# Small-head attention: two heads at a time on 64-row halves, trials reordered over three banks

## What was changed

Two heads now share the 128 partitions: head x of a pair has its 48 parts in rows 64x to 64x+47 and its maxima in row 64x+48, so scores and trials are products of 49 and 48 rows in the lower or upper half. A slot of scores is a pair of heads in two banks, with one exponential over both; the diagonal mask of the scores becomes four products of 64 rows. The mask of a diagonal trial stays one product of 128 rows. Scores have two pairs of banks, trials and turned outputs share three, the output has one. The weighing comes two tile steps behind instead of one, in two pieces of columns, and the trials are asked for in a fixed order (`pieces`, `own_at`, `next_at`) in place of a computed share. In layer 2 the null key is repeated, loaded once for all heads, and takes one product pair per half. `read_trial` keeps one `tensor_reduce` per trial on VectorE. The maxima now travel in four DMAs per half instead of one.

```diff
-        self.q_sb = [s.sb(f"{tag}_q{i}", [P, terms, 2, G, GRP], self.part) for i in range(2)]
-        self.k_sb = [s.sb(f"{tag}_k{i}", [P, terms, G, SEQ + 32 * self.null], self.part) for i in range(2)]
+        self.q_sb = [s.sb(f"{tag}_q{i}", [P, J, 2, GRP], BF16) for i in range(2)]
+        self.k_sb = [s.sb(f"{tag}_k{i}", [P, J, SEQ + self.first_key], BF16) for i in range(2)]
...
-    LAG, E_RING = (1, 3) if h.small else (3, 6)
+    LAG, E_RING, BANKS, DELAY = 2, 4, 3, 2
...
-    slots = [(st, g) for st, (_, t) in enumerate(steps) for g in range(1 if t == NULL else G)]
+    slots = [(st, j) for st, (_, t) in enumerate(steps) for j in range(1 if t == NULL else J)]
...
-        trials += [("max", g, t, part) for g in range(G) for t in range(half * HT, (half + 1) * HT) for part in range(half + 1)]
+    pieces = (((3, 0), (0, 0), (1, 0), (2, 0)), ((7, 0), (7, 1), (6, 0), (5, 0), (4, 0), (5, 1), (4, 1), (6, 1)))
+        trials += [("max", j, t, part) for t, part in pieces[half] for j in range(J)]
...
-        ps = [s.ps(f"{tag}_ps{i}", [P, GRP]) for i in range(RING)]
-        pm = [s.ps(f"{tag}_pm{i}", [P, GRP]) for i in range(RING)]
-        po = [s.ps(f"{tag}_po{i}", [P, GRP]) for i in range(2)]
+        pairs = [s.ps(f"{tag}_pair{i}", [P, 2, GRP]) for i in range(2)]
+        banks = [s.ps(f"{tag}_bank{i}", [P, GRP]) for i in range(BANKS)]
+        po = s.ps(f"{tag}_po", [P, GRP])
...
-                dst = q[b][max_row:max_row + 1, max_term, half, :, :].rearrange("o g n -> o (g n)")
-                sp.dma_start(dst.bitcast(h.moved), max_rows[half][:, :].bitcast(h.moved)).then_inc(max_in[half], 16)
+                for x in range(2):
+                    for j in range(J):
+                        at = (x * J + j) * HT
+                        dst = q[b][64 * x + MAX_ROW:64 * x + MAX_ROW + 1, j, half, :]
+                        sp.dma_start(dst, max_rows[half][at:at + HT, :]).then_inc(max_in[half], 16)
...
-                    ins = nc.tensor.matmul(bank[:, 0:hi - lo], lhs, k[b][0:lead, 0, g, lo:hi], start=True, stop=not diag)
-                    if diag:
-                        ins = nc.tensor.matmul(bank[:, t * P - lo:hi - lo], ident_b[:, :], above_b[:, :], start=False, stop=True)
+                    ins = nc.tensor.matmul(bank[:, 0:hi - lo], q[b][rows, j, t // HT, t % HT * P:(t % HT + 1) * P],
+                                           k[b][rows, j, KEYS + lo:KEYS + hi], start=True, stop=not on_diagonal(m))
+                    if on_diagonal(m):
+                        ins = nc.tensor.matmul(bank[:, hi - lo - P:hi - lo], above_b[:, 0, :], above_b[:, 1, :], start=False, stop=True)
...
+                    for x in range(2):
+                        rows = head_rows(x, ROWS)
+                        ins = nc.tensor.matmul(pair[:, x, lo:], k[b][rows, j, KEYS + t * P:KEYS + (t + 1) * P], q[b][rows, j, half, lo:],
+                                               start=True, stop=not diag)
+                    for half_of in range(2) if diag else ():
+                        for x in range(2):
+                            rows = head_rows(x, 64)
+                            ins = nc.tensor.matmul(pair[:, x, lo:lo + P], halves_b[rows, 0, half_of, :], halves_b[rows, 1, half_of, :],
+                                                   start=False, stop=half_of == 1)
...
-                    nc.scalar.activation(e[st % E_RING][:, g, lo:], ps[n % RING][:, lo:], ACT.Exp, scale=scale).then_inc(exp_done, 1)
+                        nc.scalar.activation(e[e_at[st]][:, 2 * j:2 * j + 2, lo:], got[:, :, lo:], ACT.Exp, scale=scale).then_inc(exp_done, 1)
...
-                    nc.vector.tensor_reduce(out=dst, in_=bank[:, 0:hi], op=ALU.max, axis=AX.X, negate=True).then_inc(trial_read, 1)
+                    ins = nc.vector.tensor_reduce(out=to[:, x, j, t % HT:t % HT + 1], in_=bank[:, 0:hi - lo], op=ALU.max, axis=AX.X, negate=True)
```

More of the change, by code:

```diff
@@ L1003 @@
 class Heads:
+    G, J, OUT_ROWS = 4, 2, 32
+    MAX_ROW = 48
     def __init__(self, nc, tag, width, null):
         self.tag, self.width, self.null = tag, width, null
[L1008 to L1014, removed]
@@ L1576, in stage_attend @@
     NS = len(steps)
-    H0 = sum(1 for half, _ in steps if half == 0)
-    slots = [(st, g) for st, (_, t) in enumerate(steps) for g in range(1 if t == NULL else G)]
+    H0 = NS - sum(half for half, _ in steps)
+    slots = [(st, j) for st, (_, t) in enumerate(steps) for j in range(1 if t == NULL else J)]
     NSLOT = len(slots)
-    slot_end = [max(n for n, (s_, _) in enumerate(slots) if s_ == st) + 1 for st in range(NS)]
-    trials = [] if h.small else [("project", x, part) for part in range(2) for x in "qk"]
@@ new lines, in stage_attend @@
+    body_at = {}
+    for n in range(NSLOT):
+        body_at[n] = [one for m in own_at.get(n, ()) if m not in turn_at for one in singles("own", m)]
+        body_at[n] += [one for m in next_at.get(n, ()) for one in singles("next", m)]
+        body_at[n] += [("own", m, 0) for m in own_at.get(n, ()) if m in turn_at]
+        body_at[n] += [("out", 0, 0)] * (n == own_out) + [("late", 1, 0)] * (n == late_out)
+    body = [one for n in range(NSLOT) for one in body_at[n]]
+    last_body = [one for one in body if one[0] != "next"] + [("late", 1, 0)]
@@ new lines, in stage_attend @@
+    B = len(body)
+    HALF_1 = next(m for m in range(NT) if trials[m][0] == "max" and trials[m][2] >= HT)
+    LAST_A = max(n for n, (st, _) in enumerate(slots) if steps[st] == (1, HT - 1))
+    LAST_MAX = max(m for m in range(NT) if trials[m][0] == "max")
+    assert any(LAST_MAX in ms for ms in own_at.values())
+    P0 = next(at for at, one in enumerate(body) if one[0] == "next")
+    M0 = B - P0
+    place = {is_last: {one: at for at, one in reversed(list(enumerate(of)))} for is_last, of in ((False, body), (True, last_body))}
@@ new lines, in stage_attend @@
+    short = [trials.index(("max", 1, t, t // HT)) for t in (0, 4)]
+    shifts = [at for at, one in enumerate(body) if one[0] == "next" and one[1] in short and one[2] == 0][:-B % BANKS]
+    bank_of = {one: (at + sum(at >= x for x in shifts)) % BANKS for at, one in enumerate(body)}
+    taken = [bank_of[one] for one in body]
+    user_before = {False: [next(x for x in range(at - 1, at - B - 1, -1) if taken[x] == taken[at]) for at in range(B)]}
+    last_taken = [bank_of[one] for one in last_body]
@@ new lines, in stage_attend @@
+    user_before[True] = [next(x for x in range(at - 1, at - B - 1, -1) if (last_taken if x >= 0 else taken)[x] == last_taken[at])
+                         for at in range(len(last_body))]
+    FIRST = 9 + next(at for at, one in enumerate(body) if one[0] == "next" and one[1] == turn_at[0])
+    waiting = [("early", at) for at in range(FIRST, B)] + body
+    normal = {one: n for n in range(NSLOT) for one in body_at[n]}
+    first_at = {}
+    for n in range(NSLOT):
+        first_at[n] = []
+        while waiting and len(first_at[n]) < 5 and normal.get(waiting[0], 0) <= n:
+            first_at[n].append(waiting.pop(0))
@@ new lines, in stage_attend, with done_at @@
+    assert not waiting
+    def done_at(of, half, is_last):
+        return max((place[is_last and kind == "own"][kind, m, 1] - (B if kind == "next" else 0))
+                   for kind, items in (("own", own_at), ("next", next_at)) for ms in items.values() for m in ms if m in asked
+                   and (trials[m][1] if trials[m][0] == "null" else trials[m][2] // HT) == half)
+    tiled = [st for st in range(NS) if steps[st][1] != NULL]
+    e_at = {st: n % E_RING for n, st in enumerate(tiled)}
@@ new lines, in stage_attend, with first_query, trial_keys @@
+    e_at.update({st: E_RING + half for st, (half, t) in enumerate(steps) if t == NULL})
+    step_before = [next(m - NS if m >= st else m for m in (*range(st - 1, -1, -1), *range(NS - 1, st - 1, -1)) if e_at[m] == e_at[st])
+                   for st in range(NS)]
+    def first_query(st):
+        half, t = steps[st]
+        return 0 if t == NULL else max(0, t * P - half * GRP)
+    def trial_keys(m):
+        _, _, t, part = trials[m]
+        return part * GRP, min((part + 1) * GRP, (t + 1) * P)
@@ new lines, in stage_attend @@
+        neg_max = [s.sb(f"{tag}_neg_max{half}", [P, 2, J, HT]) for half in range(2)]
+        neg_max_left = s.sb(f"{tag}_neg_max_left", [P, 2, J, HT])
+        max_rows = [s.sb(f"{tag}_max_rows{half}", [G * HT, P], BF16) for half in range(2)]
+        out_sb = s.sb(f"{tag}_out", [P, 2, GRP])
+        inverse = s.sb(f"{tag}_inverse", [P, 2, HT, G])
+        above = s.sb(f"{tag}_above", [P, P])
+        above_b = s.sb(f"{tag}_above_b", [P, 2, P], BF16)
+        halves = s.sb(f"{tag}_halves", [P, 2, 2, P])
@@ L1635, in stage_attend @@
[L1635 to L1638, removed]
-        block = s.block()
[L1640 to L1646, removed]
@@ L1647, in stage_attend @@
-        NP = len(pieces)
-        piece_at = {slot_end[H0 + LAG] + (0 if h.small else 1): (0,)}
```

(157 more changed lines are left out.)

529 lines of the change are left out of this document (175 added, 354 removed).

## The computation

```python
# layer 2 (a2): a null key and null value ahead of 1024 keys, rotary halves
scores = einsum('bhqd,bhkd->bhqk', qs, ks_full) * sem_scale + einsum('bhqd,bhkd->bhqk', qg, kg_full) * geo_scale
scores = where(mask, scores, NEG)            # causal, the null key always seen
probs = softmax(scores)
out = einsum('bhqk,bhkd->bhqd', probs, v_full)
# layer 3 (a3): no null key
scores = einsum('bhqd,bhkd->bhqk', Q, K) / D_HEAD ** 0.5
probs = softmax(scores + causal)
```

## Baseline

| what | value |
|---|---|
| time, median of 3 runs | 2299.45 us (2298.76 to 2304.55) |
| time of the profiled execution | 2304.71 us |
| its span in the profile | 2303.1 us |
| PE busy | 1954.1 us (85%) |
| DVE busy | 1590.8 us (69%) |
| ACT busy | 1152.6 us (50%) |
| POOL busy | 761.9 us (33%) |
| mean granted TensorE clock | 0.915 |

### Its profile

One profiled execution on the slowest core, in us unless ns is written; L12 is line 12 of the kernel. 1 busy time (PEld: TensorE's weight loads), 2 busy tenths in 40 slices (PEclk: granted clock), 3 DMA queues, 4 the chain that ended last, 5 costly groups with the idle time before them and its releaser, 6 DMA issues. The chain is left out here.

```text
span 2303.1 us, 39037 instructions
## 1 busy us (share of the span) xinstructions
PE 1954.1 (85%) x12097; PEld 1216.2 (53%) x12097; DVE 1590.8 (69%) x3396; ACT 1152.6 (50%) x2099; POOL 761.9 (33%) x500
## 2 busy tenths in 40 slices
PE   6699999569999999999624369999986599998998
PEld 4267777336666666666412233444445334443776
DVE  5969999545555656565488667676737577774898
ACT  1055555236666666666412123666653246666554
POOL 0347776325565555555300020000014200000665
PEclk9999999779999999999857667999998689999999
DMA  1056666100000000000000041101032500110664
GB/s 41 0 128 145 151 144 144 42 3 1 3 2 2 0 2 2 0 2 0 11 0 0 9 140 19 30 17 24 14 67 48 145 15 15 28 28 2 154 150 104
DMA packets 56434, 105.48 MB, mean 46 GB/s; under 512 B 10132, under 2 KB 38324, under 8 KB 49192
## 3 DMA queue, kind: packets, MB, share of 16 engines
q1 hardware_dynamic: 55640, 103.76, 19.7%
q10 hardware_dynamic: 720, 0.79, 0.1%
HBM read 89.90 MB, written 14.55 MB: 45 GB/s over the span
## 5 line engine op out<-in xcount | busy, mean ns | idle before, releaser
L1306 POOL TENSOR_TENSOR a_e_lo_sb<-a_e_sb,a_e_hi_sb 128x1024 fp32r<-128x1024 f32 x192 | 351.5, 1835 | 325.6 <-ACT a_e_hi_sb L1448 323.8
L1989 ACT ACTIVATE a_e_sb<-a_ps 128x512 f32<-128x512 f32 (+3 forms) x784 | 343.9, 495 | 220.7 <-PE a_ps L1877 122.7
L2061 DVE TENSOR_REDUCE a_neg_max_sb<-a_pm 128x1 f32<-128x512 f32 (+3 forms) x768 | 382.1, 551 | 100.8 <-PE a_pm L1838 65.7
L989 POOL TENSOR_TENSOR e_hidden_sb<-e_prod_sb,e_share_sb 128x512 f32<-128x512 f32 x224 | 336.5, 1522 | 158.6 <-DVE e_prod_sb L953 124.4
L1836 PE MATMUL a_pm<-a_k_sb,a_q_sb 96*128 96x512 bf16 (+3 forms) x768 | 256.2, 351 | 26.5 <-DMA a_k_sb<-a_k_parts 22.4
L962 DVE TENSOR_TENSOR e_hid_lo_sb<-e_hidden_sb,e_hid_hi_sb 128x512 fp32r<-128x512 f32 x224 | 268.3, 1200 | 0.1
L1874 PE MATMUL a_ps<-a_q_sb,a_k_sb 97*128 97x512 bf16 (+3 forms) x768 | 246.1, 333 | 5.9 <-ACT a_e_sb L1989 5.4
L1463 ACT ACTIVATE a_e_sb<-a_ps 128x1024 f32<-128x1024 f32 x192 | 155.4, 809 | 174.8 <-PE a_ps L1359 174.8
L915 ACT ACTIVATE e_silu_sb<-e_pg 128x512 f32<-128x512 f32 x224 | 134.0, 598 | 197.5 <-PE e_pu L845 197.4
L1795 POOL COPY a_vv_sb<-a_v_sb 128x288 f32 (+1 forms) x16 | 7.1, 454 | 548.7 <-PE a_po L1905 478.8
L953 DVE TENSOR_TENSOR e_prod_sb<-e_pu,e_silu_sb 128x512 f32<-128x512 f32 x224 | 153.5, 685 | 26.0 <-ACT e_silu_sb L915 26.0
(11 more groups left out here) (332 smaller groups left out, 4003.7 us busy)
## 6 DMA issues: line engine op xcount, KB each, us to landing
e_share_sb<-e_shares SPq DMA_DIRECT2D x112, 512.0 KB, 6.3
e_gu_sb<-in_e_w SPq DMA_DIRECT2D x56, 128.0 KB, 5.4
a_q_parts<-a_q_part_sb SPq DMA_DIRECT2D x24, 256.0 KB, 3.3
a_q_sb<-a_q_parts SPq DMA_DIRECT2D x64, 96.0 KB, 3.1
e_dn_sb<-in_e_w SPq DMA_DIRECT2D x56, 64.0 KB, 6.0
a_k_parts<-a_k_part_sb SPq DMA_DIRECT2D x12, 256.2 KB, 4.0
a_k_sb<-a_k_parts SPq DMA_DIRECT2D x32, 96.1 KB, 3.3
a_k_parts<-a_k_part_sb SPq DMA_DIRECT2D x12, 256.0 KB, 3.7
```

What stands on the lines that cost most here:

```text
L989: nc.gpsimd.tensor_tensor(hidden[:, g, :], prod[g % 2][:, :], share[par][:, columns(g)], ALU.mult).then_inc(hidden_done, 1)
L1306: nc.gpsimd.tensor_tensor(e_lo[slot][:, :, lo:], e[slot][:, :, lo:], e_hi[slot][:, :, lo:].bitcast(F32), ALU.subtract).then_inc(e_split, 1)
L1989: nc.scalar.activation(e[st % E_RING][:, g, lo:], ps[n % RING][:, lo:], ACT.Exp, scale=scale).then_inc(exp_done, 1)
L2061: nc.vector.tensor_reduce(out=dst, in_=bank[:, 0:hi], op=ALU.max, axis=AX.X, negate=True).then_inc(trial_read, 1)
```

## Timing with the edit

The edit cost 5.4% of the run time.

The changed kernel takes 2424.0 us (median of 4 runs, 2419.56 to 2433.21) against 2300.19 us: a ratio of 1.0536 (95% interval 1.0518 to 1.0554), 124 us slower, where 2207 us was forecast.

What follows compares the result with a forecast made beforehand. TensorE was taken to bound both small attentions, VectorE being the next floor. Units save 8 x 5.3 + 8 x 6 = 90 us, less some 4 us: 2214 us, put at 2207 for spared waits, between 2155 and 2260.

Steps and rivals of the forecast that it cites:

- TensorE sets the pace: Both small attentions: TensorE busy 48.3 (layer 2) and 48.9 (layer 3) of 50 us, clock 1.00, VectorE and ScalarE less.
- two heads on 64-row halves take the time of one: Scores: pairs of 512 columns start every 0.23 us, as in layer 1; 18 fewer products take away 4 us per unit.
- have a 128-row mask between the two heads and keep their time: Diagonal trials were to save nothing; only trials off the diagonal (16 of 36) pair, for another 1.8 us per unit.
- the whole forecast gain of about 90 us: Eight units each of layers 3 and 2: 8 x 5.3 + 8 x 6 = 90 us, before some 4 us for filling and draining.
- the weighing stays as it is: In a unit of the small attentions, weighing, masks and VectorE maxima were to stay unchanged; no cost was counted.
- The size of a unit: With about 1 us of waits, a unit was to take about 28 us in layer 3 and 30 us in layer 2.
- if a TensorE with gaps is granted 0.66: Counter-case: 25 us of products become 38 us, 3 us more per unit than now, time near 2350 us; slower 0.08.

## Review

### Why the prediction was wrong

The main cause of the 124 us is one product: the causal mask of a diagonal trial, left at 128 rows between products of 48 rows. With that mask alone made of two 64-row products the kernel took 2299 us, 125 us less than the 2424 us of the change, and as long as before it. The 125 us hold the changes of tile shape that go, the masked trials that now run side by side, and a higher clock; how much each has is estimated, not measured.

- That TensorE sets the pace was right: it is busy 689 of the 712 us of the two small attentions.
- That two heads on 64-row halves take the time of one was right where no mask stands between them. Two unmasked trials or scores side by side start the next pair about 0.23 us later, as the 64-row pairs of layer 1 did in the kernel before.
- The step that failed said of the trials on the diagonal that they "have a 128-row mask between the two heads and keep their time". They do not: a masked trial of 384 columns went from 0.22 to 0.42 us, 0.10 us lost at each change between 64 and 128 rows. That is an estimate of 32 x 16 x 0.20 = 102 us, more than the whole forecast gain of about 90 us. With the trial mask as two 64-row products in the kernel before, where no heads are paired, the kernel took 2404 us, 102 us more, at an unchanged clock; the second mask product can be at most some 28 us of that.
- A second term was put at nothing: the prediction said that the weighing stays as it is. The change cuts it into two pieces of columns, 365 groups of eight products where there were 208, and each group begins and ends with a change of tile shape. That is an estimate of 38 us at full clock; no run puts the weighing back, so it is not shown as a cause.
- The size of a unit came out near the forecast once the masks had 64 rows, in part by luck: 29.4 us at full clock in layer 3, where 28 was forecast, against 34.2 us in the change and 33.5 before. The masked trials then run side by side as well, which the forecast did not count (ten products of 512 columns at 0.23 us, 2.3 us a unit), and the weighing in two pieces takes about as much away again (38 us over 16 units, 2.4 us a unit); both are estimates.
- How it could come out slower was named, at too low a price: "if a TensorE with gaps is granted 0.66", 2350 us, chance 0.08. The clock of the two stages fell from 0.95 and 0.94 to 0.79 and 0.81, time at 1.2 GHz went from 66 to 286 us, and by half of that the clock cost up to 110 us. But the profile shows no such gaps: it has TensorE busy 49 of 50 us at 1.2 GHz. In the profile a trial's busy time of 0.32 us reaches past the start of its mask 0.26 us after it, so the 0.10 us lost at a change count as busy; whether they are the gaps is not shown. Three edits raised the clock: masks of 64 rows (286 to 145 us at 1.2 GHz), 63 and 64 rows read in place of 48 and 49 (213 us, and 34 us of time), and TensorE's loop over the units written out (249 us, and 38 us of time). Their effects overlap and do not add up, and switches among products of 96 and 97 rows left the clock alone (0.95 and 0.94). So few rows, switches and stops together go with the low clock; by what rule stays open.
- Stops of 2.5 to 3.6 us, in which TensorE does nothing at the jump back of its loop over the units, were not foreseen. Written out, TensorE's loop has none. With the loop they grow with the length of a round: none before, with some 640 products in a round of layer 2 and 530 in layer 3, nor with the second mask product there (710 and 600); 3.4 and 3.6 us in the change with some 870, 2.8 and 2.5 us with 750; 3.9 and 4.0 us with masks of 64 rows and 930, 3.2 us with 810. The run that reads 63 and 64 rows has one stop out of line (2.4 us with 870). The page's instruction queue carried 84 packets in the change and 39 before, but 70 with the loop written out, where nothing stops. Why TensorE stops was not tried further.

The Trainium skill, "TensorE: Matmul & The Clock Gate", section "What's actually happening", says that the clock is gated by how busy TensorE has been of late, and that the throttled state is the default. The traces agree on the throttled start of each stage (0.50 from 1400 to 1450 us in the change); they differ in that the busy time of the profile does not tell which level holds, as the 49 of 50 us at 1.2 GHz show.

With masks of 64 rows and the loop written out the kernel took 2268 us, 0.985 of before. To the forecast 2207 us some 60 us are still missing there. At 1.2 GHz it spends 107 us where the kernel before spent 66, worth some 20 us at most, and the weighing in two pieces is still in it; the rest stays open.

### What to carry to other kernels

When products move to 64-row halves, move every product between them too, small masks above all: one product of 128 rows splits the pair, and about 0.10 us is lost on both sides of it. Count every change of tile shape, those round a weighing cut into pieces too. Before counting a saving at full clock, ask what the new products do to the clock: here it rose when the switches went, when the products read more rows and when the long loop was written out, and TensorE looked fully busy at half speed.

### What the runs showed of the hardware

- A change between products of 64 and of 128 rows costs about 0.10 us at 2.4 GHz, also where both are on one accumulating bank (0.42 against 0.22 us for a masked trial). A change from a tile of 128 columns to strips of 32 costs about as much (0.31 against 0.22 us).
- The profile can show TensorE busy nearly all the time at 1.2 GHz: in the changed kernel 65 of 68 us, from 1384 to 1452 us.
- Reading 63 and 64 rows in place of 48 and 49, with zeros in the added rows of the queries, took 73 us off the time at 1.2 GHz.
- A jump back in TensorE's loop stopped it for 2.4 to 4.0 us where a round had 750 products or more, and not at all at 710 or fewer. In the changed kernel the clock then fell for some 17 to 45 us.
